# A perceiver block on one core: scan inputs in PSUM, products with C on GpSimd, state sums by transposes

## The chip, the cores and the metric

One of the eight cores of a Trainium2 chip runs the whole program in one launch. The metric is device time in microseconds. TensorE multiplies matrices into PSUM (eight banks of 512 float32 per partition); VectorE (DVE), ScalarE (ACT) and GpSimd (POOL) do the rest; SyncE (SP) issues the loads and stores. Each engine works through its own list in order and waits on semaphores.

## The reference

For two batches of 128 tokens and width 256, with 2048 keys each, everything in float32:

```
x = x + softmax(mask(layernorm(x) @ ctx.T / 16)) @ ctx
h, gate = split(layernorm(x) @ in_proj_w)              # 512 channels each
u = silu(conv4(h) + b)                                 # causal, 4 taps per channel
dt, B, C = rms of the three parts of u @ x_proj_w      # 128, 16, 16
dt = softplus(dt @ dt_proj_w + dt_proj_b)
s_t = exp(dt_t * A) * s_(t-1) + dt_t * u_t * B_t       # 512 channels x 16 states, 128 steps
y_t = sum over states(s_t * C_t) + u_t * D
x = x + (y * silu(gate)) @ out_proj_w
x = x + sum over 16 experts (c_e * swiglu_e) + shared  # top 6 of 16, normalised; all are computed
```

The inputs scale the weights (by up to 8) and the mask hides the last keys of each batch.

## The kernel before

Channels lie on partitions in four tiles (CT), tokens along the free axis. The kernel is staged by batch: attention of batch 0, then its projections, convolution and rates beside attention of batch 1, then the scans of batch 0 beside the projections of batch 1, then the scans of batch 1 beside batch 0's experts, at last batch 1's experts. All orders are written out by hand, one list per engine, at the end of each engine's function.

Attention: scores(b, j) puts 512 keys in one bank of `work` (two products and a mask row, L1133, L1139), bank_max and row_max take the maximum of all four banks, softmax_exp (L467) the exponents, transposes (L1146) turn them, readout (L1157) multiplies them with the context. warm_up (L1115) issues multiplications whose result nobody reads.

Scans: a channel tile has two halves of eight states, so there are 16 half tiles, m = 0 to 15, eight per batch. For each: decays (ACT, L532) writes 8 x 128 factors exp(dt * A) into `dA`; make_input (L271) writes dt * u * B into the ring `st` in SBUF (GpSimd for 14 of them, DVE for 0 and 15); recur (DVE, L842) scans along tokens in place; multiply_by_c (L281) multiplies by C (DVE for 14, GpSimd for 2 and 5). In batch 0 sum_states (PE, L1228) adds the eight states by products with an identity, two passes each; in batch 1 fold (GpSimd, L392) adds the halves and sum_folded (DVE, L855) sums. gated (DVE, L864, L868) adds u * D and multiplies with the gate, one tile at a time. B and C are spread over the partitions by spread (PE, L1219): products that pick a row out of three bfloat16 parts, copied by ACT or DVE into `bc_sb` (L521, L804). The four buffers of `st` and `dA` are taken in turns.

conv (DVE, L754): three taps for four tiles in twelve operations, the fourth by ACT (L491). softplus is abs and exp on ACT, then additions on DVE, a logarithm on ACT, with a table load on each side (L508 to L517). rsqrt_var and rsqrt_rms (GpSimd, L370 to L379) take reciprocal roots as a power.

Experts: gate_up (PE, L1271 for batch 0 in float32, L1266 for batch 1 from two parts, high and low, made by high (ACT, L562) and low (DVE L921, GpSimd L399)), ffn_tanh (ACT, L547, L552), twice_silu (DVE, L912), product (GpSimd, L409) for batch 0, turn_h (PE, L1282), hT_copy (ACT, L573) and down (PE, L1292), for nine pairs of experts.

SP's queue (L317 to L354) holds the loads of x, the mask, both contexts and the projections' weights, then waits for the readouts (L329 to L335) and loads the experts' weights over the context, then stores.

## Time and profile before

| what | us |
|---|---|
| median of 3 runs | 236.37 |
| lowest and highest | 234.64, 236.95 |
| span of the profiled execution, first to last instruction | 233.3 |
| DVE busy | 177.5 (76%) |
| PE busy | 173.6 (74%) |
| ACT busy | 110.2 (47%) |
| POOL busy | 99.2 (42%) |

The page gives the profiled execution's span and no time of its own beside it. Busy time is the time in which an engine executes; a matmul's busy time overlaps its neighbours', so PE's is not PE at its peak. A busy share is an average: the stages have different limits, and the stretches below show them apart. The granted clock of TensorE is 1 at 2.4 GHz and 0.5 at 1.2 GHz; its mean is 0.911.

### The profile page before, as it was taken

How to read it: one execution, taken by the hardware profiler on the slowest of the kernel's cores; microseconds unless marked ns; L12 is line 12 of the kernel's file. 1: busy time of each engine (PE TensorE's matmuls, PEld its weight loads, DVE VectorE, ACT ScalarE, POOL GpSimd, SP SyncE). 2: the span in 40 equal slices, each digit the busy share in tenths (PEclk: the TensorE clock that was granted, in tenths of full speed). 3: DMA queues.
4: the chain of work that ended last, by engine and by line, in shares of the span. 5: the costliest groups of instructions: out<-in, count | busy, mean ns of one | idle time of the engine just before them, and what ended most of it. 6: DMA issues, size and time to landing. Idle time of an engine off the chain costs nothing.

```text
span 233.3 us, 2803 instructions
## 1 busy us (share of the span) xinstructions
PE 173.6 (74%) x894; PEld 138.0 (59%) x894; DVE 177.5 (76%) x259; ACT 110.2 (47%) x312; POOL 99.2 (42%) x61
## 2 busy tenths in 40 slices
PE   7999989699287083827356681975686779999994
PEld 6548745488187083727354650553364659899992
DVE  3643129589899979999999899988999875766641
ACT  2007033589357184587705044576033355576640
POOL 3000000105544336254924603697746581377630
PEclk9999999999859869788957898599799999999999
DMA  5999999920993000000000000000000000000000
GB/s 154 350 365 384 367 353 333 334 98 20 297 351 139 0 0 0 0 0 3 0 0 1 0 1 0 0 0 3 1 0 0 0 0 0 27 0 1 3 0 22
DMA packets 14704, 21.05 MB, mean 90 GB/s; under 512 B 1153, under 2 KB 9953, under 8 KB 14690
## 3 DMA queue, kind: packets, MB, share of 16 engines
q1 hardware_dynamic: 14690, 20.88, 27.3%
q8 instruction: 7, 0.11, 0.2%
q14 instruction: 7, 0.06, 0.1%
HBM read 20.61 MB, written 0.26 MB: 89 GB/s over the span
## 4 chain that ended last, share of the span: by engine, by line
PE 39%; DVE 34%; issue 14%; POOL 8%; ACT 3%; DMA 1%; DVEq 0%; ACTq 0%; POOLq 0%
DVE st L842 8%; PE work L1266 7%; PE acc_ps L1292 6%; PE work L1133 6%; DVE st L281 5%; DVE cg L754 3%; PE tok_ps L1157 3%; PE acc_ps L1174 2%; DVE xn_sb L700 2%; POOL bc L409 2%; PE work L1271 2%; PE tr_ps L1282 2%; POOL st L392 2%; DVE y_sb L855 2%; PE xt_ps L1184 2%
## 5 line engine op out<-in xcount | busy, mean ns | idle before, releaser
L842 DVE TENSOR_TENSOR_SCAN st<-dA,st 128x1024 f32<-128x1024 f32 x16 | 40.6, 2545 | 0.0
L532 ACT ACTIVATE dA<-dt_sb,negA_sb 128x127 f32<-128x127 f32 x128 | 38.8, 393 | 1.6 <-DVE dt_sb L827 1.6
L1271 PE MATMUL work<-big,xT_sb 128*128 128x352 f32 x72 | 26.7, 517 | 9.9 <-DVE ffn_buf L912 5.4
L1228 PE MATMUL work<-st,ident 128*128 128x128 f32 x128 | 20.8, 332 | 12.6 <-DVE st L281 12.6
L271 POOL TENSOR_TENSOR st<-probs,dtu_sb 128x1024 f32<-128x1024 f32 x7 | 20.5, 2931 | 17.4 <-DVE y_sb L855 6.7
L1228 PEld LDWEIGHTS work<-st,ident 128*128 128x128 f32 x128 | 19.9, 246 | 13.2 <-DVE st L281 13.2
L1292 PE MATMUL acc_ps<-big,ffn_buf 128*128 128x256 f32 (+1 forms) x108 | 26.1, 380 | 0.6 <-ACT ffn_buf L575 0.6
L399 POOL TENSOR_TENSOR w_lo<-big,w_hi 128x704 fp32r<-128x704 f32 x9 | 20.2, 2239 | 13.8 <-ACT w_hi L562 8.6
L1271 PEld LDWEIGHTS work<-big,xT_sb 128*128 128x128 f32 x72 | 14.7, 217 | 18.1 <-issue 13.6
L271 POOL TENSOR_TENSOR st<-bc,dtu_sb 128x1024 f32<-128x1024 f32 x7 | 17.7, 2537 | 14.1 <-DVE dtu_sb L833 8.2
L1292 PEld LDWEIGHTS acc_ps<-big,ffn_buf 128*128 128x128 f32 (+1 forms) x108 | 20.0, 190 | 3.8 <-ACT ffn_buf L575 0.9
L409 POOL TENSOR_TENSOR bc<-ffn_buf,bc 128x352 f32<-128x352 f32 x9 | 15.7, 1746 | 12.7 <-DVE ffn_buf L912 12.7
L547 ACT ACTIVATE ffn_buf<-work 128x176 f32<-128x176 f32 x36 | 11.5, 319 | 18.2 <-PE work L1266 12.3
L462 ACT COPY xT_sb<-xt_ps 128x256 f32<-128x256 f32 x6 | 2.2, 372 | 37.7 <-PE xt_ps L1122 37.7
L912 DVE SCALAR_TENSOR_TENSOR ffn_buf<-ffn_buf,work 128x176 f32<-128x176 f32 (+1 forms) x27 | 10.6, 393 | 9.5 <-ACT ffn_buf L547 8.9
L370 POOL TENSOR_SCALAR ve<-mv 128x1 f32<-128x1 f32 x6 | 2.5, 411 | 34.5 <-DVE mv L694 34.5
L281 DVE TENSOR_TENSOR st<-st,bc 128x1024 f32<-128x1024 f32 x6 | 15.7, 2623 | 0.1
L1133 PE MATMUL work<-big,xT_sb 128*128 128x512 f32 x32 | 15.7, 614 | 0.0
L573 ACT COPY ffn_buf<-tr_ps 128x256 f32<-128x256 f32 x18 | 6.7, 372 | 18.1 <-PE tr_ps L1282 17.9
L1157 PE MATMUL tok_ps<-big,probs 128*128 128x256 f32 x64 | 15.0, 383 | 0.0
L281 DVE TENSOR_TENSOR st<-st,probs 128x1024 f32<-128x1024 f32 x8 | 14.5, 1824 | 0.1
L1266 PE MATMUL work<-w_hi,x_hi 128*128 128x352 f32 x36 | 13.9, 386 | 0.0
(150 smaller groups left out, 368.3 us busy)
## 6 DMA issues: line engine op xcount, KB each, us to landing
big<-in_w SPq DMA_DIRECT2D x9, 704.0 KB, 8.2
big<-in_ctx_t SPq DMA_DIRECT2D x8, 512.0 KB, 8.8
big<-in_ctx_n SPq DMA_DIRECT2D x4, 1024.0 KB, 12.9
big<-in_w SPq DMA_DIRECT2D x9, 256.0 KB, 8.1
inw_sb<-in_in_w SPq DMA_DIRECT2D x1, 1024.0 KB, 12.3
big<-in_w SPq DMA_DIRECT2D x9, 96.0 KB, 7.9
outw_sb<-in_out_w SPq DMA_DIRECT2D x1, 512.0 KB, 12.8
xw_sb<-in_x_w SPq DMA_DIRECT2D x1, 320.0 KB, 9.0
```

The costliest lines, as they stand in the source:

```text
L271: ops.tensor_tensor(st[:, m % 4], bm, dtu_sb[:, b, i:i + 1, :].to_broadcast([P, NH, T]), ALU.mult).then_inc(ready, 1)
L281: ops.tensor_tensor(flat, flat, bc_sb[b][:, lo:lo + NH * T], ALU.mult).then_inc(ready, 1)
L399: g.tensor_tensor(w13_lo[:, p % 2, n13 // 2:n13], w13_flat(p)[:, n13 // 2:n13], w13_hi[:, p % 3, n13 // 2:n13].bitcast(F32), ALU.subtract) ...
L409: g.tensor_tensor(h0_sb[:, p % 3].rearrange("p (e i) -> p e i", e=2), tg[:, k:k + 2, :], up_w[:, k:k + 2, :], ALU.mult).then_inc(s["prod_r ...
L532: last = a.activation(dA[:, m % 4, n, 1:T], dt_sb[:, b, i, 1:T], ACT.Exp, scale=negA_sb[:, i, nn:nn + 1])
L842: v.tensor_tensor_scan(flat, dA[:, m % 4].rearrange("p n t -> p (n t)"), flat, 0.0, ALU.mult, ALU.add).then_inc(s["scan_done"], 1)
L1133: t_.matmul(work[:, j, :], xT_sb[:, b, c, :], ctxT_sb(b)[:, c, j * 512:(j + 1) * 512], start=(c == 0), stop=False)
L1157: last = t_.matmul(ro_ps, pT_sb[:, c, :], ctxN_sb(b)[:, c, :], start=(c == 0), stop=(c == 4 * KB - 1))
L1228: last = t_.matmul(work[:, m // 2, 0:T], ident[:, :], st[:, m % 4, n, :], start=(m % 2 == 0 and n == 0), stop=(m % 2 == 1 and n == NH - 1))
L1266: last = t_.matmul(work[:, k % 4, 0:2 * I], x_part, w_part, start=(c == 0 and w_part is w_hi and x_part is xh), stop=(c == KD - 1 and x_pa ...
L1271: last = t_.matmul(work[:, k % 4, 0:2 * I], xT_sb[:, b, c, :], w13_sb(p)[:, c, e, :], start=(c == 0), stop=(c == KD - 1))
L1292: last = t_.matmul(acc_ps[:, b * D:(b + 1) * D], hT[0:m, k % 2, c * P:(c + 1) * P], w2_sb(p)[0:m, c, :], start=(p == 0 and c == 0), stop=( ...
```

## The change

- PSUM: `work` has six banks, of which two (`in_ps`) hold the scan's input. inputs(m) is always on DVE and writes there; recur reads its second operand there and writes the state to `st` in SBUF.
- times_c(m), on GpSimd, does the products with C of all half tiles but the last of each batch (times_c_last, DVE, in two halves). It waits for the next half tile's input.
- sum_states, for both batches, accumulates transposes: the state is the stationary operand, the identity moves, and the sum lies with tokens on partitions. skip_D adds u * D by a diagonal matrix before it. gated is done for three tiles at once and for the last; turn_y and yT_copy turn the result back for out_proj.
- B and C: turn_bc transposes 32 rows, SP stores them to a scratch tensor in HBM and loads each quarter, 4 KB, to all 128 partitions (spread_bc); only the first half tile's B comes by products (pick_B). The three-part split and spread go.
- Attention of batch 0 takes the keys in two groups: group_max gives the exponents of the first two banks their own maximum, rescale and half_residual bring the two to one. Scores are made of centred x, and the rate is ScalarE's scale. Mask products come first, in a batch of their own.
- The convolution is products with diagonal matrices (make_taps on GpSimd) for tiles 0 and 1 of batch 0 and all of batch 1; conv_half does tiles 2 and 3 of batch 0 on DVE. The biases of the convolution and of dt come by products with split rows.
- Third norm: residual2 sums by its accumulator, norm2 centres only, variance2 (ACT) squares, and the rate goes into the tanh's scale, the router's exponent and the shares (rate_sq). The softmax of the router isn't normalised before the top 6.
- Batch 1's dt and dt * u are on GpSimd. The experts' rows are cut into 25 chunks of 128 in place of 27 pieces; the shared expert comes first, and gate_up has a ring of three banks instead of four. The context is laid out with 4 KB per partition and group. All warm_up calls but the first are gone.
- Orders: batch 0's experts and batch 1's scans alternate finely on all engines, and part of batch 1's gate_up stands before batch 0's last downs. On ACT decay_rates stands ahead of pT_copy(0, 2). On PE in_proj(1) and conv(1) stand between sum_states(2) and sum_states(3); one score group, scores(1, 1), stands ahead of turn_dt(0).

```diff
-        work = psum("work", [P, 4, 512])
+        work = psum("work", [P, 6, 512])
...
+        in_ps = work[:, 0:2].rearrange("p a k -> p (a k)")
...
+            def spread_bc(b):
+                sp.wait_ge(s["bcT_ready"], b + 1)
+                sp.dma_start(bc_rows[b].rearrange("a h (n t) -> (a h n) t", t=T), bcT[:, b, :]).then_inc(bc_saved, 16)
+                sp.wait_ge(bc_saved, 16 * (b + 1))
+                for q in range(QUARTERS) if b else (1, 2, 0, 3):
+                    sp.dma_start(bc_sb[b][:, q * QUARTER:(q + 1) * QUARTER],
+                                 bc_rows[b, q // 2, q % 2:q % 2 + 1, :].to_broadcast([P, QUARTER])).then_inc(ld_bc[b][q], 16)
+            spread_bc(0)
             sp.wait_ge(s["readout_ready"], 1)
...
+            spread_bc(1)
             for b in range(B):
...
+            def make_taps(k):
+                pool.wait_ge(s["half_ready"], 1)
+                lo, hi = CT // 2 * k, CT // 2 * (k + 1)
+                n = TAPS * (hi - lo)
+                g.tensor_tensor(taps[:, lo:hi].rearrange("p c k q -> p (c k) q"),
+                                ident[:, :].unsqueeze(1).to_broadcast([P, n, P]),
+                                half_sb[:, lo:hi, :].rearrange("p c k -> p (c k)").unsqueeze(2).to_broadcast([P, n, P]),
+                                ALU.mult).then_inc(s["taps_ready"], 1)
...
+            def softplus_dt():
+                pool.wait_ge(s["q_ready"], B)
+                pool.wait_ge(s["ln_ready"], 2 * B)
+                g.tensor_tensor(dt_sb[:, 1], z_sb[:, :, :], th[:, :, :], ALU.add).then_inc(s["dt1_ready"], 1)
...
+            def times_c(m):
+                b, half = m // (2 * CT), m % 2
+                lo = (N + half * NH) * T
+                flat = st[:, m % 4].rearrange("p n t -> p (n t)")
+                pool.wait_ge(s["scan_done"], m + 1)
+                if m + 1 < 4 * CT and m + 1 != 2 * CT:
+                    pool.wait_ge(s["dBu_ready"], m + 2)
+                pool.wait_ge(ld_bc[b][2 + half], 16)
+                g.tensor_tensor(flat, flat, bc_sb[b][:, lo:lo + NH * T], ALU.mult).then_inc(s["mulC_done"], 1)
...
+            def centre0(b):
+                dve.wait_ge(var_ready, b + 1)
+                v.tensor_scalar(xn_sb[:, b, :], x_sb[:, b, :], mv[:, b, 0, 0:1], None, ALU.subtract).then_inc(xn_ready, 1)
...
+            def group_max():
+                dve.wait_ge(s["preset"], FLOOR)
+                dve.wait_ge(s["max4_done"], KB // 2)
+                v.reduce_max(mxa[:, :], mx4[:, 0, 0:KB // 2 + 1], AX.X).then_inc(s["maxa_done"], 1)
+                dve.wait_ge(s["maxa_done"], 1)
+                dve.wait_ge(rstd_ready, 1)
+                v.tensor_scalar(nma[:, :], mxa[:, :], rstd[:, 0, 0:1], -1.0, ALU.mult, ALU.mult).then_inc(s["nma_ready"], 1)
...
+            def inputs(m):
+                b, i, half = m // (2 * CT), m // 2 % CT, m % 2
+                if i <= 1 and not half and not b:
+                    dve.wait_ge(s["dtu_ready"], i + 1)
+                elif m == 2 * CT:
+                    dve.wait_ge(s["dtu1_ready"], 1)
+                if m == 0:
+                    dve.wait_ge(s["picked"], 1)
+                elif i == 0 or m == 2:
+                    dve.wait_ge(ld_bc[b][half], 16)
+                if m:
+                    dve.wait_ge(s["scan_done"], m)
+                bm = in_ps.rearrange("p (n t) -> p n t", n=NH) if m == 0 else bc_sb[b][:, half * NH * T:(half + 1) * NH * T].rearrange("p (n t) -> p n t", n=NH)
+                v.tensor_tensor(in_ps.rearrange("p (n t) -> p n t", n=NH), bm,
+                                dtu_sb[:, b, i:i + 1, :].to_broadcast([P, NH, T]),
+                                ALU.mult).then_inc(s["dBu_ready"], 1)
...
-                v.tensor_tensor_scan(flat, dA[:, m % 4].rearrange("p n t -> p (n t)"), flat, 0.0,
-                                     ALU.mult, ALU.add).then_inc(s["scan_done"], 1)
+            def recur(m):
+                dve.wait_ge(s["dA_ready"], m + 1)
+                dve.wait_ge(s["dBu_ready"], m + 1)
+                if m == 2:
+                    dve.wait_ge(s["scores_ready"], 2 * KB)
+                if m >= 4:
+                    dve.wait_ge(s["y_psum"], m - 3)
+                v.tensor_tensor_scan(st[:, m % 4].rearrange("p n t -> p (n t)"),
+                                     dA[:, m % 4].rearrange("p n t -> p (n t)"), in_ps, 0.0,
+                                     ALU.mult, ALU.add).then_inc(s["scan_done"], 1)
...
+            def times_c_last(b):
...
+                for q in range(2):
+                    at = slice(q * NH * T // 2, (q + 1) * NH * T // 2)
+                    v.tensor_tensor(flat[:, at], flat[:, at], bc_sb[b][:, (N + NH) * T:2 * N * T][:, at],
+                                    ALU.mult).then_inc(s["mulC_dve"], 1)
...
+            def gated(q):
+                b, lo, hi = Y_PARTS[q]
+                dve.wait_ge(s["y_psum"], 2 * (CT * b + hi))
+                dve.wait_ge(s["sg_ready"], b + 1)
+                sg = sg_sb[:, b].rearrange("p c t -> p (c t)")[:, lo * P:hi * P]
+                v.scalar_tensor_tensor(out=sg, in0=y_ps(b, lo, hi), scalar=0.5, in1=sg,
                                        op0=ALU.mult, op1=ALU.mult).then_inc(s["yg_ready"], 1)
...
             def residual2(b):
                 dve.wait_ge(s["op_ready"], b + 1)
+                v.scalar_tensor_tensor(out=x2_sb[:, b, :], in0=op_ps(b), scalar=1.0, in1=x1_sb[:, b, :], op0=ALU.mult,
+                                       op1=ALU.add, accum_out=sum2(b)).then_inc(s["x2_ready"], 1)
                 dve.wait_ge(s["x2_ready"], b + 1)
+                v.tensor_scalar(mean2(b), sum2(b), 1.0 / D, None, ALU.mult).then_inc(s["mean2_ready"], 1)
...
+            def variance2(b):
+                act.wait_ge(xn_ready, 2 * B + b + 1)
+                act.wait_ge(xT_psum, 2 * B + b)
+                a.activation(xn_sb[:, 1 - b, :], xn_sb[:, b, :], ACT.Square, scale=float(D) ** -0.5,
+                             accum_out=var2(b)).then_inc(s["var2_ready"], 1)
...
+            inputs(0)
+            recur(0)
             attn_sums(1)
+            inputs(1)
+            recur(1)
+            inputs(2)
+            recur(2)
+            inputs(3)
             residual1(1)
+            recur(3)
             norm1(1)
+            inputs(4)
+            recur(4)
+            inputs(5)
+            recur(5)
+            inputs(6)
+            silu_h(1, 0)
+            recur(6)
+            inputs(7)
+            gate_sum(1)
+            normed_dt(1)
+            gated(0)
             dtT_copy(1)
+            normed_bc(1)
+            recur(7)
             softplus_w(1)
+            times_c_last(0)
             softplus_rounding(1)
             softplus_base(1)
+            gated(1)
+            bcT_copy(1)
             residual2(0)
             norm2(0)
             route(0)
+            twice_silu(0)
+            inputs(8)
+            twice_silu(1)
+            recur(8)
+            twice_silu(2)
+            inputs(9)
+            twice_silu(3)
+            twice_silu(4)
+            recur(9)
+            twice_silu(5)
+            inputs(10)
+            twice_silu(6)
+            twice_silu(7)
+            recur(10)
+            inputs(11)
+            twice_silu(8)
+            recur(11)
+            twice_silu(9)
+            inputs(12)
+            twice_silu(10)
+            recur(12)
+            twice_silu(11)
+            inputs(13)
+            recur(13)
+            twice_silu(12)
+            twice_silu(13)
+            inputs(14)
+            recur(14)
+            inputs(15)
+            twice_silu(14)
+            recur(15)
+            gated(2)
+            times_c_last(1)
+            gated(3)
...
+            def conv(b):
+                pe.wait_ge(s["picks_made"], 3)
+                pe.wait_ge(s["rows_split"], 6)
+                pe.wait_ge(xT_ready, B + b + 1)
+                n = CONV_PE[b]
+                t_.matmul(conv_ps[:, 0:n * T].rearrange("p (c t) -> p c t", c=n), row_parts[:, 0, :], half_rows[:, 0:n, :],
+                          start=True, stop=False)
+                pe.wait_ge(s["taps_ready"], b + 1)
+                pe.wait_ge(s["hpad_ready"], b + 1)
+                for i in range(n):
+                    for k in range(TAPS):
+                        last = t_.matmul(conv_ps[:, i * T:(i + 1) * T], taps[:, i, k, :], hpad[:, i, k:k + T],
+                                         start=False, stop=(i == n - 1 and k == TAPS - 1))
+                last.then_inc(s["conv_ready"], 1)
...
             def sum_states(m):
-                times_c_done(pe, m)
+                b, i, half = m // (2 * CT), m // 2 % CT, m % 2
+                if m % (2 * CT) == 2 * CT - 1:
+                    pe.wait_ge(s["mulC_dve"], 2 * b + 1)
+                else:
+                    pe.wait_ge(s["mulC_done"], m + 1 - b)
+                y = y_ps(b, i, i + 1)
                 for n in range(NH):
-                    last = t_.matmul(work[:, m // 2, 0:T], ident[:, :], st[:, m % 4, n, :],
-                                     start=(m % 2 == 0 and n == 0), stop=(m % 2 == 1 and n == NH - 1))
+                    if n == NH // 2 and m % (2 * CT) == 2 * CT - 1:
+                        pe.wait_ge(s["mulC_dve"], 2 * b + 2)
+                    last = t_.matmul(y, st[:, m % 4, n, :], ident[:, :], start=False,
+                                     stop=(half == 1 and n == NH - 1), is_transpose=True)
                 last.then_inc(s["y_psum"], 1)
...
```

## Rows read from the trace of the kernel before

**Rows 1.** Busy time by stretch: start:end, length, busy (instructions) per engine, PEclk, DMA, GB/s.
```profile
0.00:27.70 27.70, 26.03 (x111) 18.44 (x112) 9.81 (x33) 6.14 (x14) 2.32 (x11) 1.00 0.96 322
27.70:57.40 29.70, 26.73 (x149) 18.78 (x148) 20.61 (x52) 17.09 (x44) 5.31 (x5) 1.00 0.75 237
57.40:119.80 62.40, 32.63 (x222) 30.48 (x221) 59.56 (x55) 36.40 (x108) 31.68 (x15) 0.81 0.23 76
119.80:185.10 65.30, 45.32 (x178) 32.21 (x177) 61.14 (x58) 24.98 (x88) 36.51 (x17) 0.87 0.00 1
185.10:195.20 10.10, 8.53 (x43) 6.80 (x44) 5.93 (x11) 6.67 (x13) 7.23 (x6) 1.00 0.00 0
195.20:233.30 38.10, 34.35 (x198) 31.24 (x196) 20.45 (x57) 18.94 (x46) 16.09 (x7) 1.00 0.03 8
```

**Rows 2.** Groups of VectorE by form: busy us, mean ns, idle before.
```profile
L842 DVE TENSOR_TENSOR_SCAN st<-dA,st 128x1024 f32<-128x1024 f32 x16 | 40.6, 2545 | 0.0
L281 DVE TENSOR_TENSOR st<-st,bc 128x1024 f32<-128x1024 f32 x6 | 15.7, 2623 | 0.1
```

**Rows 3.** Timeline of VectorE: start, length, instruction, idle before and releaser.
```profile
5.38 0.41 DVE L700 TENSOR_SCALAR xn_sb<-x_sb,mv,rstd 128x256 f32<-128x256 f32 x1 [0.56 <-POOL rstd L372]
...
64.27 3.37 DVE L281 TENSOR_TENSOR st<-st,bc 128x1024 f32<-128x1024 f32 x1
...
69.88 1.23 DVE L281 TENSOR_TENSOR st<-st,bc 128x1024 f32<-128x1024 f32 x1
...
104.11 2.28 DVE L842 TENSOR_TENSOR_SCAN st<-dA,st 128x1024 f32<-128x1024 f32 x1
...
112.26 3.84 DVE L842 TENSOR_TENSOR_SCAN st<-dA,st 128x1024 f32<-128x1024 f32 x1
```

**Rows 4.** Timeline of GpSimd: inputs, a product with C, an expert product.
```profile
61.86 4.70 POOL L271 TENSOR_TENSOR st<-bc,dtu_sb 128x1024 f32<-128x1024 f32 x2
...
73.38 2.37 POOL L281 TENSOR_TENSOR st<-st,bc 128x1024 f32<-128x1024 f32 x1 [6.82 <-DVE st L842]
...
108.05 10.18 POOL L271 TENSOR_TENSOR st<-probs,dtu_sb 128x1024 f32<-128x1024 f32 x3 [5.54 <-DVE dtu_sb L833]
...
146.25 0.97 POOL L409 TENSOR_TENSOR bc<-ffn_buf,bc 128x352 f32<-128x352 f32 x1 [4.07 <-DVE ffn_buf L912]
```

**Rows 5.** Timeline of TensorE: scores, readout, in_proj of both batches, transposes, experts.
```profile
9.58 1.98 PE L1133 MATMUL work<-big,xT_sb 128*128 128x512 f32 x4
...
21.45 6.21 PE L1157 MATMUL tok_ps<-big,probs 128*128 128x256 f32 x28
...
31.30 2.05 PE L1174 MATMUL acc_ps<-xT_sb,inw_sb 128*128 128x128 f32 x16 [0.46 <-ACT xT_sb L462]
...
45.55 1.04 PE L1146 MATMUL work<-ident,probs 128*128 128x128 f32 x8
...
65.56 3.73 PE L1174 MATMUL acc_ps<-xT_sb,inw_sb 128*128 128x128 f32 x16 [0.46 <-ACT xT_sb L462]
...
154.45 3.72 PE L1271 MATMUL work<-big,xT_sb 128*128 128x352 f32 x12
158.00 1.46 PE L1292 MATMUL acc_ps<-big,ffn_buf 128*128 128x256 f32 x6
```

**Rows 6.** Loads and stores: count, KB each, median us from issue to landing.
```profile
out<-x_sb SPq DMA_DIRECT2D x2, 128.0 KB, 1.8
chan_sb<-in_chan SPq DMA_DIRECT2D x1, 46.0 KB, 8.9
```

**Rows 7.** Timeline of ScalarE: a table load and the decays of one half tile.
```profile
49.81 1.28 ACT L513 ACT_TABLE_LOAD   x1
...
56.99 2.44 ACT L532 ACTIVATE dA<-dt_sb,negA_sb 128x127 f32<-128x127 f32 x8
```

**Rows 8.** Timeline: GpSimd's split of weights, and a half-silu that reads PSUM beside it.
```profile
203.58 2.40 POOL L399 TENSOR_TENSOR w_lo<-big,w_hi 128x704 fp32r<-128x704 f32 x1 [3.06 <-ACT w_hi L562]
...
204.40 0.34 DVE L912 SCALAR_TENSOR_TENSOR ffn_buf<-ffn_buf,work 128x176 f32<-128x176 f32 x1
```

1433 lines of the change are left out of this document (803 added, 630 removed).

## The prediction

> **What bounds the kernel now.** I read the engine line of the page, then busy time in six stretches that I cut at events of the chain: the batch 0 attention result, the first scan, the first scan of batch 1, its last gating, its first split-weight matmul, the end [rows 1]. VectorE is busy 59.6 of 62.4 us and 61.1 of 65.3 us in the two scan stretches; in the last stretch TensorE is (34.4 of 38.1). So 128 of 233 us go by VectorE's queue, the rest mostly by TensorE and a serial chain. What VectorE does there is 16 scans, 14 products with C and small work [rows 2]. Their means hide something: one product takes 1.23 us at 69.88 and 3.37 us at 64.27, one scan 2.28 us and another 3.84 us [rows 3]. The long ones lie where GpSimd works: its two operations from 61.86 last until 66.56 and three from 108.05 take 10.18 us, where one alone takes 2.37 us [rows 4]. Operations of the two engines that read two SBUF operands take turns. That exclusion, as much as the work, fills the scan stretches.
>
> **The change, stretch by stretch.** Every product and scan is taken at its undisturbed length, and a wait is added where both engines need the port.
>
> *Start to attention result of batch 0 (27.7 us).* Centring without the rate drops the 0.56 us wait for GpSimd's power [rows 3], and two of four mask matmuls move ahead of x. TensorE then has four score groups of 1.95 us each less the masks, 2 x 0.32, sixteen transposes 2.2 and the readout's 32 passes 6.9 us [rows 5]; the second half of the keys' exponent now lies behind transposes and readout of the first, and 16 idle multiplications go. From 6.8 (7.4 today, less that wait): 7.7 + 0.6 + 2.2 + 6.9 = 24.2. ScalarE's queue has the decay rates, which wait for a load that lands at about 21 us (issued at 12, 8.9 us to landing, rows 6), ahead of the copies 2 and 3 of the transposed probabilities: 1.3 us more. **25.5 us**, 2.2 less.
>
> *To the first scan (29.7 us).* 3.6 us from the result to in_proj at 31.30 [rows 5] stay. Then, by the same operations' durations before, 2.05 (in_proj), 0.4 (pad copy), 1.9 (16 convolution passes, in place of twelve VectorE operations), 0.75 (tanh, product), 1.35 (x_proj), 1.3 (squares, power; one column), 0.35, 1.0 (a score group stands in front of the transpose), 0.6, 1.0 (dt_proj), 1.3 (abs, exp), two table loads of 1.28, logarithms 0.8 and the decays of one half tile, 2.44 [rows 5, 7]: 21.4. Two bank maxima, the row maximum, dtu and the input (1.2) put about 2 us on it. Against today three score groups no longer stand ahead of x_proj, and no dt held by a GpSimd input stands ahead of the scan. **23.4 us**, 6.3 less. B and C go to memory and back meanwhile, five more loads on SP's queue: a store took 1.8 us from issue to landing, and even 46 KB took 8.9 us on full queues [rows 6]. The queues are empty here, the weights behind them wait and are wanted 40 us later; half 1 of B is wanted about 9 us after the transpose. Nothing, at most 5 us.
>
> *First scans of batch 0 to first scan of batch 1 (62.4 us).* Eight scans x 2.28 = 18.2, eight inputs x 1.22 = 9.8 (the form of the product at 69.88), together 28. Other work on VectorE, each at its undisturbed length: attention sums and residual 1.6, norm 0.4, silu and gate 1.4, dt and copies 1.3, gated 0.8, softplus 1.8, last product in halves 1.4, residual and centring 1.1, routing 1.7, one half-silu 0.3: 12. Waits: ScalarE's decays and exponents at the start 1.5, the 32 convolution passes of batch 1 with in_proj at half clock (3.73 against 1.95 us for 16, rows 5) ahead of scan 6, 2.5; out_proj to routing, a chain, 3. **47 us**, 15.4 less. The product with C (2.4 us on GpSimd) starts when the next input is done and lies under a scan of 2.28 us.
>
> *Scans of batch 1 (65.3 us).* Eight scans 18.3, seven inputs 8.5, fifteen half-silus x 0.34 = 5.1, gatings and the last product 2.1: 34. GpSimd has seven products with C (16.6) and eight expert products at 0.97 (7.8) [rows 4]; only VectorE's inputs meet them, about 0.7 us each: 5.6. TensorE gets sixteen transposes per tile where it had 32 passes (8 transposes took 1.04 us, 16 passes 2.05, rows 5), but now under all of batch 0's experts: 18 gate-ups x 1.24, five downs x 1.46, six turns x 0.4 (three transposes), 8 tiles x 1.04: 22.3 + 7.3 + 2.4 + 8.3 = 40. Both near 40, in fixed orders. **41 us**, 24.3 less.
>
> *To batch 1's experts (10.1 us).* One tile to turn and multiply, no bn_stats, no wait for the rate (1.5), no norm held by the port: **6 us**, 4.1 less. *Experts of batch 1 (38.1 us).* 25 chunks of transposes and downs in place of 27 save 1 us; down 7 and 8 and two turns of batch 0 are left over, 3: **40 us**, 1.9 more.
>
> The sum: 25.5 + 23.4 + 47 + 41 + 6 + 40 = 183 us of span. In the overlapped stretches four fixed orders wait for each other; today 7 us of 128 are idle on VectorE in such stretches, so I add 4: 187. The page gives a span of 233.3 us and no time of its own; the median of three runs is 3.1 above it (1.3 to 3.7). With the same on top: **190 us**, 46 less.
>
> **What no row shows.** (a) A scan with its second operand in PSUM. Nearest rows: a scan from SBUF 2.28 and, beside GpSimd, 3.84 us; the half-silu, which reads one operand in PSUM, stays at 0.34 us under GpSimd's split of the weights [rows 8]. I take 2.28, by that nearest row; upper end 3.84, which over 16 would be 25 us; below 2.28 nothing, since the recurrence is one element after the other. (b) An input written to PSUM: 1.22, upper end 3.4, as a product beside GpSimd; no gain, the same elements go by. (c) Transposes that add: 0.13 us each as plain ones, up to a pass at half clock, 0.23; TensorE then has 40 + 6. (d) The way by memory: above.
>
> The trace shows products and scans held by GpSimd and a half-silu that isn't [rows 3, 4, 8]. The Trainium skill (SBUF — State Buffer, "Who interferes with whom") says that only a VectorE operation with two SBUF inputs or in a two-port mode contends with GpSimd's reads. By it (a) is 2.28 in every case, which gives the sum above; by the upper rows it would be 25 us more. It speaks against one part: inputs still have two SBUF operands, so each can wait for a whole product, a rival below. Another of its tables (VectorE: DVE Perf Modes, the errata table) gives an operation with a PSUM source 62 cycles more than one from SBUF; as an estimate of that page, 16 scans would cost 1 us more. No row here shows such a difference.
>
> **Rivals.**
> 1. *Inputs and scans keep taking turns with GpSimd.* The input waits for the product of two scans ago, and that for a scan: a half tile costs 1.22 + 2.28 + 2.37 = 5.9 in place of 3.5 us. Over 16 that is 38 us, of which the waits already in the sum (12) are a part: 26 more, 216. For it: two rows of held scans. Against: the half-silu, and the order that starts a product just behind an input. 5%.
> 2. *TensorE becomes the bound of batch 1's scans.* The warm-ups in front of out_proj and between are gone; the granted clock is 0.81 and 0.87 in the two scan stretches with them [rows 1]. At half clock for a third of 40 us and of the convolutions: 13 + 2 more, 205. 12%.
> 3. *B and C of batch 1 are late.* Store and broadcasts stand behind all expert weights on SP's queue and wait for the transpose, which by my order is copied 8 us ahead of input 8. The store's 1.8 and a broadcast of 3 to 4 fit into that. If the broadcast takes the 8.9 us of full queues, input 8 is 3 us late, if the store does too, 10; VectorE stands, and all behind it: 193 to 200, I take 197. 13%; inside my range.
> 4. *Slower than before.* The scan from two PSUM banks runs at a fraction of its rate. The gain is 46 us over 16 half tiles, so it decides at 2.9 us more for scan and input together: 6.4 for 3.5. At twice 3.5 the time is 190 + 56 = 246. No row of VectorE reading PSUM shows it (maxima, copies, half-silus). 2%.
> 5. *The change doesn't do what it says:* the orders gain less since stalls only move; half the gain, 213. 5%.
> 6. *Better:* the fixed orders fit, and no 4 us are lost, convolution at full clock: 178. 5%.
>
> **Numbers.** The forecast itself (181 to 200) has 58%. The range of 180 to 208 takes in rivals 2 and 3 and leaves out 1, 4, 5 and part of 6: about 17%. This kernel can't tell changes under about 1% from none. Faster by over 1%: 0.97; within 1%: 0.01; slower: 0.02 (rival 4).
>
> **What would show it.** Scans 2.28 us at every place, also beside GpSimd: (a) holds; at 3.8, rival 1. Inputs at 1.22 with some up to 3. The six stretches at 25, 23, 47, 41, 6, 40. VectorE busy some 40 us less in the two scan stretches (40 + 34 + 6 for 121), products with C on GpSimd at 2.4. A granted clock under 0.8 with TensorE always busy in batch 1's scans: rival 2. VectorE idle ahead of input 8 for a DMA: rival 3. I am wrong if the first scan comes after 55 us or if batch 1's scans take over 50.

## The result and the profile after

Six runs of the changed kernel have a median of 173.1 us (172.4 to 175.4), those of the kernel before beside them 235.6 us (234.6 to 237.1): a ratio of 0.733, interval 0.729 to 0.737. The prediction was 190 us in a range of 180 to 208: the direction was right, and the time lies 17 us under it and 7 us under the range. Medians and ranges, here and below, are of all runs; ratios are of those within 1.5% of the kernel's fastest. The profiled execution took 173.29 us, with a span of 171.5; its mean granted clock was 0.98.

The engine line of the page: TensorE, busy 92% of the span, is now above VectorE's 71%.

```profile
PE 157.0 (92%) x816; PEld 121.4 (71%) x816; DVE 122.4 (71%) x234; ACT 104.1 (61%) x286; POOL 80.7 (47%) x67
```

Busy time in the same six stretches (columns as in [rows 1]):

```profile
0.00:23.80 23.80, 22.10 (x90) 15.13 (x90) 13.28 (x46) 6.41 (x14) 4.01 (x11) 1.00 0.94 337
23.80:46.80 23.00, 20.97 (x98) 12.25 (x98) 14.03 (x38) 10.96 (x29) 6.27 (x8) 0.99 0.59 195
46.80:93.60 46.80, 39.59 (x226) 32.28 (x227) 38.22 (x54) 34.25 (x105) 23.54 (x19) 0.93 0.75 267
93.60:128.30 34.70, 33.85 (x177) 25.39 (x175) 32.93 (x33) 28.90 (x90) 26.78 (x15) 1.00 0.01 2
128.30:132.90 4.60, 4.57 (x22) 3.84 (x23) 2.32 (x8) 3.52 (x12) 3.73 (x4) 1.00 0.00 0
132.90:171.50 38.60, 35.91 (x208) 32.53 (x206) 21.60 (x60) 20.11 (x41) 16.36 (x12) 1.00 0.02 8
```

The two scan stretches were 62.4 and 65.3 us and are 46.8 and 34.7; VectorE is busy 71.2 us in them where it was 120.7. Those two give 46.2 of the 61.8 us that the span lost; 10.6 came before the first scan and 5.0 behind the last gating.

The groups of scans, products with C and input products by form (busy us, mean ns, idle before), which answer to [rows 2, 4]:

```profile
L1044 DVE TENSOR_TENSOR_SCAN st<-dA,work 128x1024 f32<-128x1024 f32 x16 | 36.5, 2280 | 1.6 <-ACT dA L649 1.1
...
L474 POOL TENSOR_TENSOR st<-st,probs 128x1024 f32<-128x1024 f32 x7 | 16.5, 2359 | 5.2 <-ACT bc L675 2.7 <-issue 1.3 <-DVE work L1032 1.2
L474 POOL TENSOR_TENSOR st<-st,bc 128x1024 f32<-128x1024 f32 x7 | 16.5, 2356 | 20.1 <-DVE work L1032 17.6 <-issue 2.6
...
L494 POOL TENSOR_TENSOR bc<-ffn_buf,bc 128x352 f32<-128x352 f32 x9 | 12.3, 1368 | 4.2 <-DVE ffn_buf L1112 4.2
...
L1032 DVE TENSOR_TENSOR work<-probs,dtu_sb 128x1024 f32<-128x1024 f32 x8 | 11.0, 1378 | 0.1
...
L1032 DVE TENSOR_TENSOR work<-bc,dtu_sb 128x1024 f32<-128x1024 f32 x7 | 8.6, 1231 | 0.3
...
L1032 DVE TENSOR_TENSOR work<-work,dtu_sb 128x1024 f32<-128x1024 f32 x1 | 1.2, 1232 | 0.1
```

Every scan takes 2.28 us, where the mean was 2.545 [rows 2]; the longest of [rows 3], 3.84 us, has no successor. Input 0, whose B lies in PSUM, takes as long as those with B in SBUF (1232 and 1231 ns). Of the scan's work GpSimd has only products with C left, at 2.36 us; its expert products have a mean of 1.37, where one alone takes 0.93.

### The profile page after: what moved, and what is told of

It is laid out like the page before. It is cut to its first block and busy times, and to the rows that moved or that the text cites. A ratio compares the mean times of both kernels' runs of the same rounds, so it can differ in the third digit from the quotient of the medians.

```text
span 171.5 us, 2628 instructions
## 1 busy us (share of the span) xinstructions
PE 157.0 (92%) x816; PEld 121.4 (71%) x816; DVE 122.4 (71%) x234; ACT 104.1 (61%) x286; POOL 80.7 (47%) x67
## 5 line engine op out<-in xcount | busy, mean ns | idle before, releaser
L1044 DVE TENSOR_TENSOR_SCAN st<-dA,work 128x1024 f32<-128x1024 f32 x16 | 36.5, 2280 | 1.6 <-ACT dA L649 1.1
L474 POOL TENSOR_TENSOR st<-st,bc 128x1024 f32<-128x1024 f32 x7 | 16.5, 2356 | 20.1 <-DVE work L1032 17.6
L668 ACT ACTIVATE ffn_buf<-work,half_rate 128x176 f32<-128x176 f32 x36 | 14.6, 410 | 10.3 <-PE work L1596 9.1
L474 POOL TENSOR_TENSOR st<-st,probs 128x1024 f32<-128x1024 f32 x7 | 16.5, 2359 | 5.2 <-ACT bc L675 2.7
L1544 PE MATMUL work<-ident,st 128*128 128x128 f32 x128 | 16.6, 275 | 2.2 <-POOL st L474 1.9
L1544 PEld LDWEIGHTS work<-ident,st 128*128 128x128 f32 x128 | 14.4, 141 | 4.4 <-POOL st L474 2.3
L687 ACT CAST w_hi<-big 128x1408 fp32r<-128x1408 f32 x9 | 12.1, 1371 | 3.7 <-DVE st L1044 3.7
L1419 PE MATMUL work<-big,probs 128*128 128x256 f32 x48 | 11.6, 390 | 0.8 <-ACT probs L573 0.8
L1596 PE MATMUL work<-w_hi,x_lo 128*128 128x352 f32 x36 | 11.6, 323 | 0.0
L1596 PE MATMUL work<-w_lo,x_hi 128*128 128x352 f32 x36 | 11.6, 323 | 0.0
```

The lines of the kernel that those rows point to most:

```text
L474: g.tensor_tensor(flat, flat, bc_sb[b][:, lo:lo + NH * T], ALU.mult).then_inc(s["mulC_done"], 1)
L668: a.activation(tg[:, k % 4, :], gu_ps(k)[:, 0:I], ACT.Tanh, scale=half_rate[:, b:b + 1])\
L687: a.copy(w13_hi[:, p % 3, :], w13_flat(p)).then_inc(s["hi_ready"], 1)
L1044: v.tensor_tensor_scan(st[:, m % 4].rearrange("p n t -> p (n t)"), dA[:, m % 4].rearrange("p n t -> p (n t)"), in_ps, 0.0, ALU.mult, ALU.a ...
L1544: last = t_.matmul(y, st[:, m % 4, n, :], ident[:, :], start=False, stop=(half == 1 and n == NH - 1), is_transpose=True)
L1596: last = t_.matmul(gu_ps(k)[:, 0:2 * I], x_part, w_part, start=(c == 0 and w_part is w_hi and x_part is xh), stop=(c == KD - 1 and x_part ...
```

## The experiments

Each was timed beside runs of the kernel before on its own chip, so ratios are what is compared. The bar is the changed kernel's ratio, 0.733, and 0.737 (0.734 to 0.741) when it was run once more (e0). Where 174.6 us is named below, it is 0.733 times the 238.2 us that the kernel before took on the first chip.

**e0: the changed kernel again, unedited.**

> The changed kernel once more, unedited, as the common bar for the three kernels beside it. Its own runs so far fall at 172.4 to 173.3 us and at 175.3, and two profiles of experiments show the first eight score matmuls at 5.4 to 5.5 us where others show 3.70. Theory: the same executions differ by whether TensorE's clock is full at 6 us from the start, so this kernel gives a median of 173 to 175 us with runs up to 2.3 us apart. Rival: the spread is from elsewhere, and the first scores take 3.70 us in a slower run too.

Measured: median 174.4 us, six runs from 172.3 to 175.4, ratio 0.737 (0.734 to 0.741). The profiled run, 172.2 us of span, had its first eight score matmuls in 3.70 us. The spread of 3 us seen twice is the kernel's own. The longer runs of the unedited kernel have no profile, but those of the kernel and its edited versions show three things that differ between executions. The largest is the start: leaving out e5, whose edit lengthens it, the first scan starts between 46.4 and 47.6 us in eight profiles and between 48.6 and 49.0 in seven, and in each of those seven the first scores took 5.3 to 5.7 us. Here is TensorE's timeline of the start, of the changed kernel, and then of e7, whose start has the same instructions (start, length, instruction):

```profile
6.39 3.70 PE L1401 MATMUL work<-big,xT_sb 128*128 128x512 f32 x8
```
```profile
7.04 5.49 PE L1401 MATMUL work<-big,xT_sb 128*128 128x512 f32 x8
```

The same eight score matmuls take 3.70 us in one execution and 5.49 us in another. In the second the first three alone take 2.93 us where three take 1.45 later on, near half the pace. Yet the profile gives a granted clock of 1.00 for both starts: the slower pace is read from the durations, and that the clock is its cause isn't shown. The instructions ahead of them are the same, x lands 0.1 us later, and what decides it stays open. In e13 the profiled execution has the longer start and took 172.9 us, the five others 170.4 to 170.9.

The second difference is the first twenty gate-up matmuls of batch 0: 6.16 us in most profiles, 7.8 to 7.9 in three (e4, e5, e10), at a granted clock of 0.50 between 92 and 94 us in e5 and e10; in e10 the output projection ahead of them is slow too, 3.68 us for 1.99. The third is the last store: 1.7 us from issue to landing in the changed kernel, 2.7 to 3.3 in e4, e8, e14 and e15. With the start at full pace e0's profiled run still took 174.1 us, so these do not explain the whole spread.

**e1: inputs back in SBUF.** The scan then has two SBUF operands again; the products with C stay on GpSimd.

```diff
-v.tensor_tensor(in_ps, bm, dtu)
+v.tensor_tensor(st[:, m % 4], bm, dtu)
-v.tensor_tensor_scan(..., dA[:, m % 4], in_ps, ...)
+v.tensor_tensor_scan(..., dA[:, m % 4], st[:, m % 4], ...)
```

The input now writes to the ring, so the wait for a free buffer moves from the scan to the input.

> The changed kernel with one thing undone: the input of each scan is written to the state's own buffer in SBUF and scanned in place, so the scan has two SBUF operands; products with C stay on GpSimd. Theory P (the port): a scan and the product of the half tile before it start together and now take turns, so a half tile goes from 3.5 to up to 5.9 us; over 14 half tiles, less the waits that VectorE has anyway, 20 to 30 us more: 193 to 203. Rival W (only the work that left VectorE counts, where the input lies is the same to it): 173, within 1.

Measured: 201.3 us, ratio 0.843 (0.837 to 0.849). The timelines of batch 1's scans, of VectorE and then of GpSimd:

```profile
117.27 2.28 DVE L1042 TENSOR_TENSOR_SCAN st<-dA,st 128x1024 f32<-128x1024 f32 x1
119.47 3.31 DVE L1034 TENSOR_TENSOR st<-probs,dtu_sb 128x1024 f32<-128x1024 f32 x1
...
125.88 3.08 DVE L1034 TENSOR_TENSOR st<-probs,dtu_sb 128x1024 f32<-128x1024 f32 x1
...
129.13 2.77 DVE L1042 TENSOR_TENSOR_SCAN st<-dA,st 128x1024 f32<-128x1024 f32 x1
```
```profile
117.36 4.34 POOL L474 TENSOR_TENSOR st<-st,probs 128x1024 f32<-128x1024 f32 x1
...
123.53 4.35 POOL L474 TENSOR_TENSOR st<-st,probs 128x1024 f32<-128x1024 f32 x1
127.84 1.91 POOL L494 TENSOR_TENSOR bc<-ffn_buf,bc 128x352 f32<-128x352 f32 x1
```

Issued at 117.36, 0.09 us behind a scan, the product with C waits for all of it and lasts 4.34 us where it is 2.36 in the changed kernel; the input at 119.47 then waits for the product (3.31 for 1.22), and the scan at 129.13 for an expert product (2.77 for 2.28). The placement of one operand is worth some 27 us while GpSimd has the products with C.

**e2: products with C on VectorE**, inputs still in PSUM, and **e3: both undone** (inputs in SBUF, products with C on VectorE).

```diff
-            times_c(m)   # GpSimd, 14 times
+            times_c(m)   # VectorE, behind recur(m)
```

> The changed kernel with the 14 products with C on VectorE, each behind its scan; inputs stay in PSUM. Both theories: 14 x 1.22 = 17 us more on VectorE, of which the waits of the batch 0 scans take up some 3: 185 to 189. What tells them apart is this run beside e1 and e3.

> Both undone: inputs in SBUF, products with C on VectorE. Theory P: GpSimd has little to take turns with (nine expert products, split weights), so input placement costs 3 us at most on top of e2, against 20 to 30 in e1: 187 to 192. Rival W: as e2. If placement costs as much here as in e1, it is not the port but the scan's own speed.

Measured: e2 188.8 us, ratio 0.793 (0.790 to 0.797), inputs 1226 ns, products 1226; e3 192.2 us, 0.808 (0.803 to 0.814). The scans of e2 and of e3 by form:

```profile
L1030 DVE TENSOR_TENSOR_SCAN st<-dA,work 128x1024 f32<-128x1024 f32 x16 | 36.5, 2281 | 0.7
```
```profile
L1028 DVE TENSOR_TENSOR_SCAN st<-dA,st 128x1024 f32<-128x1024 f32 x16 | 39.1, 2444 | 0.7
```

The 14 products are 17.2 us of VectorE, and 14 of them came back as time: VectorE's queue is the path in the scans. PSUM inputs without GpSimd's products are worth only 3.4 us (e3 against e2), GpSimd's products with inputs in SBUF cost 9 (e1 against e3), and both together give 17.6 (e3 against the bar): the two edits are one.

e3 also shows what they are not. With both undone it is still 46 us under the kernel before, and its two scan stretches are 99.1 us where they were 127.7 and are 81.5. So 28.6 of the 46.2 us gained there stay: e3 keeps the inputs off GpSimd, the sums by transposes and the new orders, and has no scans held for products with C either. What each of these is worth alone no run shows, except for the transposes (e4).

**e6: the product with C doesn't wait for the next input.**

```diff
-                if m + 1 < 4 * CT and m + 1 != 2 * CT:
-                    pool.wait_ge(s["dBu_ready"], m + 2)
```

> The changed kernel, GpSimd's product with C no longer waits for the next half tile's input, so both are free at the end of the scan. Theory F (who comes first holds the port; VectorE starts the input 0.02 us behind the scan, GpSimd needs a semaphore longer): the input still goes first, GpSimd waits, 173 to 175. Rival S (either may be first, a product then holds an input for 2.4 us): up to 14 x 2.3 more, 180 to 205.

Measured: 181.9 us, ratio 0.763 (0.759 to 0.768). The theory that the input is first anyway fell. VectorE's timeline, then GpSimd's:

```profile
65.93 3.38 DVE L1030 TENSOR_TENSOR work<-bc,dtu_sb 128x1024 f32<-128x1024 f32 x1
...
75.37 1.23 DVE L1030 TENSOR_TENSOR work<-bc,dtu_sb 128x1024 f32<-128x1024 f32 x1
```
```profile
65.79 2.43 POOL L472 TENSOR_TENSOR st<-st,bc 128x1024 f32<-128x1024 f32 x1 [0.30 <-DVE st L1042]
...
75.41 3.41 POOL L472 TENSOR_TENSOR st<-st,bc 128x1024 f32<-128x1024 f32 x1 [0.24 <-DVE st L1042]
```

At 65.79 GpSimd's product took the port 0.14 us ahead of the input, which then lasts 3.38 us in place of 1.22; at 75.37 the input was first, and the product behind it lasts 3.41 in place of 2.36. Either waits for the other's whole instruction. Three inputs were held in this way in the profiled run (3.40, 3.38 and 2.89 us), 6 of the 7 us that the run lost; rival S's lower end was met. The wait in the changed kernel lets the product lie under the scan; it is worth 4% of the time.

**e10: five expert products left out**, and **e15: three done twice**.

```diff
+                if 1 <= p <= 5:      # e10: one element instead of 352
+                if 2 <= p <= 4:      # e15: the same product once more, ahead
```

> GpSimd's expert products 1 to 5 are left out but for one element each (their results are then wrong), so nothing of theirs stands beside VectorE's inputs in batch 1's scan stretch. In the changed kernel these products show 1.85 to 1.92 us beside the inputs against 0.93 alone, and the inputs 1.44 to 1.60 us against 1.22. My prediction had put 0.7 us on each of 8 inputs (5.6 us) for this meeting. Theory A (GpSimd pays nearly all of it): the inputs return to 1.22, about 1.3 us in all, and the time falls by 0 to 1.5 us, to 173 to 174.6. Theory B (the meeting costs VectorE what I put on it, in places that the inputs' rows do not show): 168 to 171 us.

> GpSimd's expert products 2, 3 and 4 are each done twice in a row (the same values are written again), so GpSimd has three more products beside VectorE's work of batch 1's scan stretch, where it shows 26.8 us of 34.7. Theory A (GpSimd waits at the shared port while VectorE's inputs of 1.22 us stay at 1.2 to 1.6): the products take 0.93 to 1.9 us each, GpSimd reaches 30 to 32 us, VectorE's inputs grow by under 0.5 us in all, and the time by 0 to 1.5 us, ratio 0.733 to 0.740. Theory B (each meeting costs VectorE 0.7 us, as my prediction had it, or delays the products with C so that the scans run out of buffers): 2 to 5 us, ratio 0.742 to 0.755.

Measured: e10 174.2 us, ratio 0.736 (0.731 to 0.742); e15 178.7 us, 0.756 (0.750 to 0.761). From the start of scan 8 to that of scan 15 it is 29.28 us in the changed kernel, 28.57 in e10, 32.31 in e15. Timelines of one round in the changed kernel, VectorE and then GpSimd, and of the same round in e15:

```profile
104.97 1.48 DVE L1032 TENSOR_TENSOR work<-probs,dtu_sb 128x1024 f32<-128x1024 f32 x1
...
106.61 2.27 DVE L1044 TENSOR_TENSOR_SCAN st<-dA,work 128x1024 f32<-128x1024 f32 x1
...
109.04 1.60 DVE L1032 TENSOR_TENSOR work<-probs,dtu_sb 128x1024 f32<-128x1024 f32 x1
```
```profile
103.00 2.35 POOL L474 TENSOR_TENSOR st<-st,probs 128x1024 f32<-128x1024 f32 x1
105.32 1.92 POOL L494 TENSOR_TENSOR bc<-ffn_buf,bc 128x352 f32<-128x352 f32 x1
107.20 2.35 POOL L474 TENSOR_TENSOR st<-st,probs 128x1024 f32<-128x1024 f32 x1
```
```profile
106.92 2.49 DVE L1036 TENSOR_TENSOR work<-probs,dtu_sb 128x1024 f32<-128x1024 f32 x1
...
109.57 2.27 DVE L1048 TENSOR_TENSOR_SCAN st<-dA,work 128x1024 f32<-128x1024 f32 x1
...
112.00 2.61 DVE L1036 TENSOR_TENSOR work<-probs,dtu_sb 128x1024 f32<-128x1024 f32 x1
```
```profile
105.96 2.36 POOL L474 TENSOR_TENSOR st<-st,probs 128x1024 f32<-128x1024 f32 x1
108.27 1.93 POOL L495 TENSOR_TENSOR bc<-ffn_buf,bc 128x352 f32<-128x352 f32 x1
110.28 0.93 POOL L498 TENSOR_TENSOR bc<-ffn_buf,bc 128x352 f32<-128x352 f32 x1
```

The product with C ends at 105.35; the input, issued at 104.97, waits for it and ends at 106.45 (1.48 for 1.22). The expert product, issued at 105.32, waits for that input and ends at 107.24 (1.92 for 0.93); the next product with C follows, to 109.52. VectorE has its next input ready at 109.04, and that one waits again (1.60). So from one input's end GpSimd needs 3.1 us and VectorE, for a scan and two half-silus, 2.6: what overhangs, half a microsecond, is about VectorE's wait (0.38). One more product of 0.93 in e15 makes the inputs 2.49, 2.61 and 2.60 us: VectorE pays all of it, 1.0 each.

In e10 theory A's numbers hold: all inputs are at 1.23 us. From scan 9 to scan 15 it is 23.93 us there against 25.07, 1.1 less; from scan 8 to 9 it is 0.4 more, beside gate-ups at the lower clock (0.50 from 92 to 94 us). That is too little for the timed runs to show. In e15 theory A's numbers fail and theory B's upper end is met (0.756 against 0.755). By the bar that is 4 to 5 us more, of which the rounds are 3.0; the profiled run also has the longer start and the longer last store of e0. So it is not 0.7 us for each meeting. In these rounds the price is nothing while GpSimd is done when the scan and the half-silus are, and from there on the whole overhang.

The rule of the Trainium skill that the prediction weighed (SBUF — State Buffer, "Who interferes with whom") says beside this that whoever issues first keeps the shared pair for its whole instruction and the other is fully blocked. It says so of two-port modes; these rows agree, for products with two SBUF operands on both engines: 3.38 for 1.22 us on one side, 3.41 for 2.36 on the other.

**e4: state sums as plain matmuls**, two passes each.

```diff
-  stop=(half == 1 and n == NH - 1), is_transpose=True)
+  stop=(half == 1 and n == NH - 1))
```

> The state sums drop the transpose flag and become fp32 matmuls with the identity, two passes each. The single-pass transposes take 1.04 us for the 8 of a half in the changed kernel; with two passes a half would take some 2.1, so TensorE gets 8 x 1.04 = 8.3 us more in batch 1's scan stretch (where it already shows 33.85 us of 34.7) and as much again in batch 0's (39.6 of 46.8). Theory: TensorE stands level with VectorE in batch 1's scan stretch, so that stretch grows by 5 to 8 us and the other by 0 to 2: 180 to 184 us against the changed kernel's 174.6 at this chip's scale. Rival: the sums run in TensorE's gaps behind VectorE's scans, and the time stays within 1.5 us (173 to 176).

Measured: 181.8 us, ratio 0.769 (0.763 to 0.774). Busy time from scan 8 to the last gating:

```profile
97.91:139.45 41.54, 41.07 (x243) 33.42 (x241) 32.35 (x33) 30.14 (x92) 26.72 (x15) 1.00 0.00 1
```

41.5 us against 34.7, with TensorE busy 41.1 instead of 33.9: the 7.2 us more of it (8.3 were expected) return as 6.8 of length. TensorE stands level with VectorE in this stretch, and the transposes that add are what keeps it there. The profiled run took 185.8 us, the others 181.0 to 182.4; it has the longer start, the slower gate-ups and the longer store of e0.

**e5: batch 0's softmax in one group.**

```diff
-                first = not b and lo < KB // 2
+                first = False
...
             bank_max(0, 1)
             group_max()
-            pT_copy(0, 0)
             bank_max(0, 2)
             bank_max(0, 3)
             row_max(0)
+            pT_copy(0, 0)
...
+            scores(0, 3)
             transposes(0, 0)
-            scores(0, 3)
```

> Batch 0's softmax goes back to one group: the first exponential waits for the maximum over all four banks, as in the kernel before, with the scores' matmuls all ahead of the first transposes. The rescaling by the running maximum is left in and multiplies by one. Theory: the two-group softmax took exponentials off the serial chain of the first stretch (23.8 us to the end of batch 0's attention), so going back costs two exponentials of 0.95 us and up to a transpose group of 1.0: the first stretch 25.5 to 27 us and the whole 176 to 178 against 174.6. Rival: the stretch is set by the loads of the context, not by the softmax's chain, and the time stays at 174 to 175.2.

Measured: 176.0 us, ratio 0.745 (0.741 to 0.750). TensorE's first transposes (idle before, releaser):

```profile
16.73 1.42 PE L1409 MATMUL work<-ident,probs 128*128 128x128 f32 x8 [2.20 <-ACT probs L562]
```

TensorE stands for 2.20 us where it had none of it, and the first stretch is 26.3 us, 2.5 more, as forecast.

**e14: batch 1's B and C stored five times** ahead of their loads.

```diff
+                    for r in range(4):
+                        sp.dma_start(bc_rows[b]..., bcT[:, b, :]).then_inc(bc_saved, 16)
+                        sp.wait_ge(bc_saved, 16 * (b + 2 + r))
```

> Batch 1's B and C are stored to HBM five times over, one store after another, before their broadcast loads are issued; a store and its wait took 1.4 us in the changed kernel, so the loads start 5.6 us later. There the loads were issued at 85.8 us, 5.5 to 6.0 us from issue to landing, and input 8 started at 92.2: some 0.4 us to spare. Theory (the transfer stands just off the path, rival 3 within half a microsecond of holding): input 8 waits for it, and the time grows by 4 to 5.5 us, ratio 0.750 to 0.762. Rival: the first quarter lands much earlier than the fourth, or the waiting is taken up by the expert work that VectorE could do meanwhile, and the time grows by under 2.5 us, ratio under 0.747.

Measured: median 176.9 us, runs from 174.0 to 182.0; the ratio of 0.738 (0.732 to 0.745) is of the three at 174.0 to 175.5. VectorE's timeline:

```profile
98.37 1.23 DVE L1036 TENSOR_TENSOR work<-probs,dtu_sb 128x1024 f32<-128x1024 f32 x1 [4.09 <-issue]
```

With 5.6 us of delay input 8 stands 4.09 us, so 1.5 us were to spare in that execution, not 0.4, and the theory's wait is there. But that execution is the longest of the six, 182.0 us: it has the longer start of e0, and behind 3.52 us of idle time TensorE's next four gate-up matmuls took 2.68 us at a granted clock of 0.50. The three runs at 174.0 to 175.5 lie 1.6 to 3 us above the changed kernel's best, as the rival has it, and no profile shows them. The runs allow that the transfer has 1.5 to 4 us to spare; how much it is in a given execution stays open. Rival 3 of the prediction was near, and did not hold.

**e7: twelve warm-ups ahead of the third state sum; e12: fourteen at three places, sized to the idle times.**

```diff
             skip_D(0, 1)
+            warm_up(12, ident[:, :], tr_ps)      # e12: 6
             sum_states(2)
...
+            warm_up(3, ident[:, :], tr_ps)       # e12 only
             turn_y(1)
...
+            warm_up(5, ident[:, :], tr_ps)       # e12 only
             xT(2, 0)
```

> Twelve warm-up matmuls of 128 columns (0.2 us each at the full clock, into a bank that is overwritten next) stand ahead of the third state sum, where TensorE idles 1.49 us before 61.6 us and the granted clock afterwards lets batch 1's in_proj take 3.54 us for 16 matmuls (1.98 us for such 16 elsewhere) and its convolution 3.74 for 32. Theory (the clock falls because TensorE idles there, my prediction's second rival in one spot): in_proj 2.0 to 2.3, the convolution 3.7, VectorE's idle 1.45 us before silu of batch 1 falls to under 0.3, and the time by 0.5 to 1.5 us to 173.1 to 174.1. Rival: the clock falls for what came before or the warm-ups themselves take the time: in_proj stays above 3 us and the time is within 0.5 of 174.6 or above.

> The changed kernel with fourteen warm-up matmuls and no other edit: 6 ahead of the third state sum (idle 1.49 us), 3 ahead of the last transpose of batch 0's gated y (idle 0.87), 5 after its output projection (idle 1.18). Theory: in_proj of batch 1 near 2.05, no clock under 0.9 between 60 and 96 us, and 0.7 to 2 us less than the unedited kernel. Rival: within 0.5 us of it, as VectorE's order sets the path in this stretch and hides TensorE's slow matmuls.

Measured: e7 174.9 us (173.0 to 176.6), ratio 0.738 (0.732 to 0.744); e12 171.9 us with all five runs between 171.8 and 172.5, 0.731 (0.729 to 0.734), beside the unedited kernel's 0.737. TensorE's timeline of in_proj of batch 1 in the changed kernel and in e12:

```profile
61.60 1.09 PE L1544 MATMUL work<-ident,st 128*128 128x128 f32 x8 [1.49 <-POOL st L474]
...
63.85 3.54 PE L1438 MATMUL acc_ps<-xT_sb,inw_sb 128*128 128x128 f32 x16 [0.46 <-ACT xT_sb L553]
```
```profile
60.08 1.50 PE L1367 MATMUL tr_ps<-ident 128*128 128x128 f32 x12
61.76 1.09 PE L1544 MATMUL work<-ident,st 128*128 128x128 f32 x8 [0.17 <-POOL st L474]
...
64.01 2.05 PE L1438 MATMUL acc_ps<-xT_sb,inw_sb 128*128 128x128 f32 x16 [0.46 <-ACT xT_sb L553]
```

Behind an idle time of 1.49 us, in_proj takes 3.54 us, at a granted clock of 0.50 from 64 to 66 us; with work in that place it takes 2.05, at 1.00. That is as both theories have it. The gain in time is shown less well: e7 has none (0.738). In e7 the 24 passes lasted 2.84 us and in_proj came 0.7 us later after the first scan, half of the 1.5 that it saved; e12's 12 passes take 1.50. The stretch from the first scan to scan 8 is 45.3 us in e12 against 46.8 and 46.9 in the two profiles of the unedited kernel, so 1.5 us are gained there. e12's runs also lie within 0.6 us of each other, where those of the unedited kernel spread by 3. But the warm-ups stand behind the start, which is the largest part of that spread, so the narrow spread, and with it part of the 2.5 us between the medians of e12 and e0, can be luck; the intervals of the ratios meet.

**e8: new orders; e11: new orders and warm-ups.** Batch 1's B and C leave earlier, batch 0's output projection goes ahead of a transpose, input 8 ahead of the router, and a copy of probabilities behind decays. Not shown: batch 0's gated y is turned and copied earlier, and scan 8's decays are made in two parts.

```diff
             recur(7)
+            bcT_copy(1)
             softplus_w(1)
...
+            inputs(8)
             route(0)
...
             sum_states(7)
+            out_proj(0)
             turn_y(1)
-            out_proj(0)
...
+            decays(0, 0, 1)
             pT_copy(1, 0)
-            decays(0, 0, 1)
```

> Only orders are changed: batch 0's first output projection (6 of 8 matmuls) goes ahead of the last transpose of its gated y, with the copy of the first three blocks moved into ScalarE's idle time before the softplus; batch 1's B and C are copied and sent out right after scan 7; the decays for scan 8 are split around the variance and the copy of the normed rows; input 8 goes ahead of the router on VectorE, into its idle 1.69 us; and decays(0,0,1) go ahead of a copy of probabilities (VectorE's 1.08 us before scan 1). Theory (VectorE's order is the path from the first scan on, so what it no longer waits for is gained): 0.5 at scan 1, 0.6 to 1.6 at the residual, 1.2 for input 8 off the path: 1.5 to 3.3 us less than the unedited kernel beside it, about 171. Rival 3 in its mild form (batch 1's B bound it all along: the 512 KB quarters land 5.5 us after their issue, and the unedited kernel had some 0.4 us to spare): input 8 waits for the transfer and under 1 us is gained.

> The kernel with the new orders, and eleven warm-up matmuls in TensorE's idle times of batch 0's stretch: 6 ahead of the third state sum, 5 after the output projection of batch 0. Theory (idle time there lets the clock fall in some executions: in three profiles the 20 gate-up matmuls after 90 us took 6.16 us with the clock full and 7.86 where it was 0.5, and one output projection of 8 took 3.68 against 1.99): batch 1's in_proj near 2.05 instead of 3.54, these falls are rarer, and the time is 0.5 to 2 us under the kernel with the orders alone. Rival: the warm-ups take as much as they save and the time is within 0.5 us of it.

Measured: e8 175.0 us, ratio 0.742 (0.738 to 0.745); e11 174.4 us, 0.741 (0.738 to 0.744). Neither is faster than the unedited kernel (0.733 and 0.737), so e8's expectation of about 171 us failed. e11 lies under e8 by 0.6 us by the medians and 0.2 by the ratios, between its theory and its rival. VectorE's timeline and TensorE's readout in e8:

```profile
50.87 2.29 DVE L1046 TENSOR_TENSOR_SCAN st<-dA,work 128x1024 f32<-128x1024 f32 x1 [0.60 <-ACT dA L649]
...
60.70 0.48 DVE L928 SCALAR_TENSOR_TENSOR x_sb<-work,rvalid,x_sb 128x256 f32<-128x256 f32 x1 [2.50 <-PE work L1421]
```
```profile
51.36 5.41 PE L1421 MATMUL work<-big,probs 128*128 128x256 f32 x16 [2.25 <-ACT probs L573]
```

The last edit gave 0.49 us at scan 1 (idle 0.60 for 1.08) and took 2.50 at the residual: the later copy left TensorE idle for 2.25 us, and 16 readout matmuls took 5.41 us (granted clock 0.62 and 0.53 from 52 to 56 us), where the changed kernel has them in 4.2. From scan 6 to scan 8 the other orders gained 1.4 us (18.75 against 20.18).

**e13: e8's orders without that last edit, and eleven warm-ups.**

> The new orders of e8_reorder without the one for the copy of probabilities (which moved batch 1's readouts later, let the clock fall to 0.6 to 0.8 in the slices around 50 us and made VectorE wait 2.50 us before batch 1's residual), and eleven warm-ups (6 ahead of the third state sum, 5 after batch 0's output projection). In e8_reorder the stretch from scan 6 to scan 8 was 18.75 us against 20.18 in the unedited kernel beside it, so these orders are worth 1.4 us. Theory: 1.4 us less than with the warm-ups alone (171.9 us on the chip of those runs, ratio 0.731), so 170.5, ratio 0.723 to 0.728. Rival: what the orders gain at scan 8 is given back by ScalarE or TensorE later, ratio 0.729 to 0.733.

Measured: 170.8 us (170.4 to 172.9), ratio 0.724 (0.720 to 0.728). Its theory, 0.723 to 0.728, holds. The ratio is 1.2 to 1.8% under the changed kernel's (0.733 and 0.737); of that kernel's two intervals the one of e0 lies above, and the first one's lower end of 0.729 just above 0.728. The stretch from the first scan to scan 8 is 43.9 us.

## Why the prediction was right and wrong

**The mechanism held.** Scans are 2.28 us everywhere (a), also beside GpSimd; products with C lie under scans at 2.36; the orders hold an input ahead of its product. VectorE lost 49.5 us in the scan stretches (40 forecast). In the kernel before, its scans and products with C were held beyond 2.28 and 1.23 us for about 17 us in all, an estimate from the means of [rows 2] and of this third group:

```profile
L281 DVE TENSOR_TENSOR st<-st,probs 128x1024 f32<-128x1024 f32 x8 | 14.5, 1824 | 0.1
```

e1 shows the exclusion that was removed, e2 and e3 that neither edit does it alone. e3 also shows that the two edits are 17.6 us of a gain of 64: the mechanism is shown for that part and, by e4, for the sums. For the convolution on TensorE, B and C by memory, the third norm and the finely alternating orders there is no run.

**The steps that failed.** The 17 us, stretch by stretch as forecast and as measured:

| stretch | forecast | measured | off |
|---|---|---|---|
| to the attention result | 25.5 | 23.8 | 1.7 |
| to the first scan | 23.4 | 23.0 | 0.4 |
| to batch 1's first scan | 47 | 46.8 | 0.2 |
| batch 1's scans | 41 | 34.7 | 6.3 |
| to batch 1's experts | 6 | 4.6 | 1.4 |
| experts of batch 1 | 40 | 38.6 | 1.4 |
| orders waiting on each other | 4 | 0 | 4.0 |
| from span to time | 3.1 | 1.8 | 1.3 |

1. *Batch 1's scans, 41 us.* Two terms of it were too large, and its own work was added up too long. "About 0.7 us each: 5.6" (eight times 0.7, for seven inputs) for VectorE's inputs beside GpSimd: the inputs show 1.48, 1.60, 1.60 and 1.44 us where 1.22 is undisturbed, the other three nothing, so 1.2 us. The last product with C, in halves, adds 0.5 (1.75 for 1.28), which makes 1.7. I had priced every meeting; e15 and e10 show that only GpSimd's overhang is paid, 0.22 to 0.38 us here. The rest was paid by GpSimd itself, in waits of 0.9 to 1.0 us that nobody waits for. And TensorE's 40 us counted every gate-up of batch 0, but the first ones ran ahead of scan 8, from 89.42 us on; and it added the lengths of groups that overlap at their ends (eight transposes take 1.04 us, and the next group starts 0.87 behind them). TensorE is busy 33.9 us in the stretch. The same holds for VectorE's own work: 34 by the sum, 31.2 of busy time without what was held. The forecast of two engines level with each other was right (e4 for TensorE, e2 for VectorE); both were shorter.
2. *The 4 us for four fixed orders.* They were added on top of stretches in which I had counted waits already (1.5 + 2.5 + 3 in batch 0's). VectorE's idle time in batch 1's scans is 1.8 us of 34.7. The named waits and the allowance for unknown ones stood for the same thing, and I counted both.
3. *Decay rates ahead of two copies, 1.3 us.* The load was issued at 10.5 and landed at 19.2 us, not at 21; ScalarE stood 1.33 us for it, TensorE behind it 0.19. The rest of the first stretch's 1.7 us is the serial sum, which came out half a microsecond too long.
4. *The ends.* To batch 1's experts I took 6 for a chain of 4.6. The 3.1 us around the span were the difference between the median of some runs and the span of another; every run on record has 1.7 to 2.0 between its own time and its own span, and the profiled one 1.8. The 1.4 us of batch 1's experts I have not taken apart.

All terms erred to the same side: each wait was taken at a price that it can reach, and I added them all. Below 181 the prediction had only rival 6, at 178, and the range left out part of that.

**What was right in size.** The first scan, 46.8 us (48.9 forecast), and batch 0's scans, 46.8 (47), with the wait for a slow in_proj in it (3.54 us; I took 3.73). The 46.8 is partly luck: VectorE's work was forecast at 40 and is 38.2, its waits at 7 and are 8.6. The cost of a PSUM source that the prediction weighed, 1 us over 16 scans, did not show: scans take 2.28 us from PSUM as from SBUF undisturbed. Transposes that add cost 0.13 us each: 8 in 1.04 us.

**The rivals.** 1 and 4 fell with the scans at 2.28. 2 fell as a bound (granted clock 1.00 in batch 1's scans) and held in small: 0.93 in batch 0's, worth 1.5 us by e12. 3 did not hold: input 8 waits for no load in the changed kernel, and e14 shows at least 1.5 us to spare. 5 was wrong in sign, since the gain is larger than forecast. 6, the fitting orders, came nearest: no 4 us were lost. The convolution ran at full clock too (32 passes in 3.74 us); in_proj ahead of it did not.

## What to carry to other kernels

- When two engines share a port, move operands and work together, and order them so that the long instruction of one lies under an instruction of the other that doesn't need the port; then compare the lengths in one round: in this kernel what overhung was paid in full and what fitted cost nothing.
- The sum of the groups' lengths isn't busy time when neighbours overlap: check it against the busy time of a stretch before adding to it.
- Price waits once: either named or as an allowance, and read the overhang, not the number of meetings.
- An order changed for 0.5 us can leave TensorE idle where its clock then falls; look at the granted clock behind each idle time that an edit makes.

## What the runs showed of the hardware

- A product with two SBUF operands on either engine waits for the other's whole instruction: 3.38 for 1.22 us on VectorE, 3.41 for 2.36 on GpSimd, 4.34 behind a whole scan in e1. A scan with one operand in PSUM stays at 2.28 us beside GpSimd's products, as do all 16.
- TensorE's granted clock fell to 0.50 behind 1.49 us of idle time (in_proj 3.54 us for 2.05) and to 0.53 behind 2.25 (e8). The idle time alone doesn't tell it: in batch 0's first gate-ups it was 1.00 in the changed kernel and 0.50 in e5 and e10, with the same instructions ahead.
- The first eight score matmuls take 3.70 or 5.3 to 5.7 us in executions with the same instructions ahead of them, while the granted clock reads 1.00 in both. It moves the first scan by about 2 us.
- The last store of 128 KB takes 1.7 us from issue to landing in some executions and 2.7 to 3.3 in others.
- A store of 16 KB took 1.4 us from issue to landing, and the four broadcast loads of 512 KB behind it 5.5 us.
